# Graph attention, layer 1: two waits moved from the VectorE selection to the ScalarE Relu of the same step

**Profiler page.** How to read it: one execution, slowest core, us unless ns; L and a number is a source line. 1 busy time by engine, 2 the same in 40 slices (tenths; PEclk the granted TensorE clock), 3 DMA queues, 4 the chain that set the end, 5 groups by cost and what they waited for, 6 DMA issues and landing times.

```text
span 2034.7 us, 28504 instructions
## 1 busy us (share of the span) xinstructions
PE 1873.2 (92%) x10817; PEld 588.1 (29%) x10817; DVE 1757.7 (86%) x1454; ACT 1406.3 (69%) x1518; POOL 1135.3 (56%) x1045
## 2 busy tenths in 40 slices
PE   5999999833999999999999999999999999999963
PEld 3333333630222222222222222222222222222233
DVE  4889889542999999999999999999999999999968
ACT  2889889311777777777777777777777777777720
POOL 0000000002777777777777777777777777777710
PEclk9999999655999999999999999999999999999988
DMA  7878774006221313122121312222121213211141
GB/s 226 281 254 285 258 258 140 11 18 120 62 78 48 78 47 78 51 72 74 52 78 47 78 47 78 52 73 77 48 78 47 78 48 78 65 60 58 45 151 46
DMA packets 176581, 194.47 MB, mean 96 GB/s; under 512 B 20348, under 2 KB 137084, under 8 KB 175996
## 3 DMA queue, kind: packets, MB, share of 16 engines
q1 hardware_dynamic: 151776, 165.50, 27.7%
q10 hardware_dynamic: 24668, 27.14, 4.0%
HBM read 164.68 MB, written 27.92 MB: 95 GB/s over the span
## 4 chain that ended last, share of the span: by engine, by line
PE 71%; DVE 3%; ACT 1%; SPq 1%; DMA 1%; issue 0%; DVEq 0%
PE l_ps L1469 51%; PE l_ps L1445 16%; PE l_ps L1455 4%; DVE o L1570 1%; DVE y L1609 1%; SPq L1207 1%; ACT l_ps L1334 1%; DMA i_table<-i_rows 0%; ACT acc_sb L1311 0%; DMA sums_in<-acc_t 0%; PE fin_ps L1560 0%; DMA acc_t<-acc_sb 0%; ACT xw_pair L1324 0%; SPq L1146 0%; DVE mean L1579 0%
## 5 line engine op out<-in xcount | busy, mean ns | idle before, releaser
L1400 DVE COPY_PREDICATED t_tile<-code_tile,l_ps 128x1024 f32<-128x1024 int8 x1024 | 1339.1, 1310 | 139.8 <-PE l_ps L1455 39.1
L1252 POOL TENSOR_SCALAR t_tile<-r_rows_sb,tau_f 128x1024 f32<-128x1024 f32 x1024 | 1129.0, 1114 | 395.2 <-PE l_ps L1469 333.7
L1334 ACT ACTIVATE l_ps<-l_ps 128x1024 f32<-128x1024 f32 x1024 | 1032.4, 1008 | 401.8 <-PE l_ps L1445 379.6
L1469 PE MATMUL l_ps<-t_tile,xw_pair 128*64 128x512 f32 x4096 | 1108.4, 620 | 0.0
L1445 PE MATMUL l_ps<-i_table,j_table 12*128 12x512 bf16 x2048 | 398.7, 386 | 43.7 <-DMA i_table<-i_rows 42.6
L1455 PE MATMUL l_ps<-i_table,j_table 6*128 6x512 bf16 x2048 | 398.7, 386 | 4.2 <-ACT l_ps L1334 3.4
L1445 PEld LDWEIGHTS l_ps<-i_table,j_table 12*128 12x128 bf16 x2048 | 96.3, 91 | 875.8 <-issue 478.0
L1469 PEld LDWEIGHTS l_ps<-t_tile,xw_pair 128*64 128x64 f32 x4096 | 203.2, 135 | 234.1 <-issue 232.7
L738 POOL MEMSET x_one<- 128x32 f32 x1 | 0.2, 153 | 368.9 <-POOLq L445 368.9
L528 ACT ACTIVATE code_t<-tp 128x2048 int8<-128x2048 bf16 x64 | 120.2, 1878 | 38.4 <-PE tp L591 36.5
L497 DVE SCALAR_TENSOR_TENSOR t<-code_t,dense 128x1024 f32<-128x1024 int8 x96 | 114.6, 1222 | 32.6 <-ACT code_t L528 32.3
(11 more groups left out here) (160 smaller groups left out, 484.5 us busy)
## 6 DMA issues: line engine op xcount, KB each, us to landing
raw<-in_adj SPq DMA_DIRECT2D x32, 2048.0 KB, 9.1
code_tile<-codes_t SPq DMA_DIRECT2D x512, 128.0 KB, 2.3
codes_t<-code_t ACTq DMA_DIRECT2D x64, 256.0 KB, 4.1
r_rows_sb<-r_rows SPq DMA_DIRECT2D x32, 512.0 KB, 10.8
acc_t<-acc_sb ACTq DMA_DIRECT2D x16, 512.0 KB, 10.2
sums_in<-acc_t SPq DMA_DIRECT2D x16, 512.0 KB, 5.7
j_table<-j_rows SPq DMA_DIRECT2D x4, 288.0 KB
xT_sb<-in_xT SPq DMA_DIRECT2D x1, 1024.0 KB, 15.3
```

The costliest lines, as they stand in the source:

```text
L1252: nc.gpsimd.tensor_scalar(t_tile[:, n % T_TILES, e, :], r0_rows[:, v % 2, e, :], NEVER, g.tau_f[:, jt, h:h + 1], ALU.min, ALU.max).then_in ...
L1334: nc.scalar.activation(half, half, ACT.Relu, scale=-1.0).then_inc(rectified, 1)
L1400: nc.vector.copy_predicated(t_tile[:, n % T_TILES, e, :], code_tile[:, n % CODE_TILES, :], slot[s % SLOTS1].rearrange("p c k -> p (c k)")) ...
L1469: last = nc.tensor.matmul(acc[e * F:(e + 1) * F, c, :], xw_pair[:, q % 2, jt, e, :], t_tile[:, n % T_TILES, e, c * BANK:(c + 1) * BANK], s ...
```

**Old kernel.**

| | before |
|---|---|
| measured, median of 3 runs | 2035.72 us (2033.67 to 2036.85) |
| profiled execution: own time / span | 2036.44 us / 2034.7 us |
| granted TensorE clock, mean | 0.959 |
| TensorE busy | 1873.2 us (92%) |
| VectorE busy | 1757.7 us (86%) |
| ScalarE busy | 1406.3 us (69%) |
| GpSimd busy | 1135.3 us (56%) |
| stretch 1000 to 1300 us: TensorE / VectorE / ScalarE / GpSimd busy | 298.76 / 276.03 / 228.60 / 232.42 us |
| granted clock in that stretch | 1.00 |

**Reference program.**

```python
x = _layernorm(x + _L0_gnn_ref(x, adj, W, a))
# layer 1: 8 heads of 64
S1 = jnp.einsum('id,kdh->ikh', Q, A1)          # rows i
S2 = jnp.einsum('jd,kdh->jkh', K, A2)          # rows j
kidx = jnp.clip(edges, 0, nb - 1)
e = S1[rows[:, None], kidx] + S2[rows[None, :], kidx]
valid = (edges >= 0)[..., None]
e = jnp.where(valid, leaky_relu(e, 0.2), 0.0)
attn = jax.nn.softmax(e, axis=1)
out = jnp.einsum('ijh,jhd->ihd', attn, Vh).reshape(n, h * d)
x = _layernorm(x + out @ Pw + Pb)
```

**Change tried.** In each step VectorE no longer waits for the base of the step and, in the first step of a tile, for its codes. ScalarE waits for both before the step's Relu. The selection still waits for the add-back, and the add-back for the Relu.

```diff
@@ scalar, merged()
                 for s in range(STEPS1):
                     n, e, v, jt, q, b = place(s)
+                    if e == 0:
+                        act.wait_ge(codes_in[n % CODE_TILES], 16 * (n // CODE_TILES + 1))
+                    act.wait_ge(base_ready, s + 1)
                     act.wait_ge(filled, s + 1)
                     half = slot[s % SLOTS1].rearrange("p c k -> p (c k)")
                     nc.scalar.activation(half, half, ACT.Relu, scale=-1.0).then_inc(rectified, 1)
@@ vector, merged()
                 for s in range(STEPS1):
                     n, e, v, jt, q, b = place(s)
-                    dve.wait_ge(base_ready, s + 1)
-                    if e == 0:
-                        dve.wait_ge(codes_in[n % CODE_TILES], 16 * (n // CODE_TILES + 1))
                     dve.wait_ge(topped, s + 1)
                     nc.vector.copy_predicated(t_tile[:, n % T_TILES, e, :], code_tile[:, n % CODE_TILES, :],
                                               slot[s % SLOTS1].rearrange("p c k -> p (c k)")).then_inc(selected, 1)
```

**After the run.** Run time went up by 2.2%.

| | before | after |
|---|---|---|
| measured median | 2036.28 us (4 runs) | 2081.18 us (4 runs, 2079.52 to 2086.51) |
| ratio | | 1.0224, 95% interval 1.0201 to 1.0248 |
| profiled execution's span | 2034.7 us | 2079.4 us |
| granted TensorE clock, mean | 0.959 | 0.959 |
| start of the first to start of the last Relu of layer 1 | 490.9 to 1946.5, 1455.6 us | 487.7 to 1991.8, 1504.1 us |

The change made the kernel 44.9 us slower. By the last row layer 1 holds all of it: 48.5 us more in 1,024 steps. It began 3.2 us earlier in this execution; that is no effect of the change, as its start moved between 483.3 and 490.9 us over the profiled executions of this document.

A forecast was written before the change was run, and what follows sets the result against it. It took a two-step TensorE and ScalarE ring to bound layer 1; fewer VectorE waits credited nothing, added ScalarE waits 0 us, perhaps 1 us lost, giving 2036.3 us, range 2031 to 2044 us.

The forecast's parts named there:

- What limits layer 1: Layer 1: a two-step ring of TensorE and ScalarE, not VectorE's own rate, sets the pace; 2.82 us, 1.41 us a step.
- VectorE's slack: VectorE in layer 1: selection ends about 0.9 us before its slot is reused, so two fewer waits are credited with nothing.
- The base and the codes come early enough: Layer 1 Relus: base halves are ready 2 and 2.3 us early; codes are loaded eight tiles, 16 steps, ahead.
- Satisfied waits pass in ScalarE's idle 0.42 us: ScalarE before most layer 1 Relus: added waits pass in idle time, 0 us, with perhaps 1 us lost.
- The other side: Layer 1 Relus each start 0.03 us later, waits not hidden: 15 us, 2051 us; chance of over 0.2% slower 0.24.

**Why the prediction was wrong.**

**The main cause.** The kernel went from 2036.28 to 2081.18 us because the order in which the waits are written put ScalarE's last-arriving wait, the one for TensorE's differences, into a separate instruction ahead of the Relu. The Relu then starts 0.51 us (first of the two steps of a tile) or 0.49 us (second step) after its differences begin, where it was 0.43 us. This start lies in the ring that sets the pace of layer 1, two steps long: differences, Relu, add-back, multiply, and the next differences but one. The ring went from 2.822 to 2.905 us, and 512 times 0.083 us is 42 of the 48.5 us by which layer 1 grew; the other 6 us lie outside the steady rings, most of them in the first 64 of its 1,024 steps, and are not explained. With the wait for the differences written first and the same base and codes waits after it, the kernel took 2036.62 us, beside 2033.64 us of the kernel before run with it.

**What limits layer 1: right.** The prediction read the pace as a ring of TensorE and ScalarE of 0.43 + 1.06 + 0.32 + 1.01 = 2.82 us for two steps, although TensorE looks busy for nearly the whole stretch. The runs bear it out. Each change of the first term, from the differences to the Relu, came back in full in the two steps: 2.88 us where the Relu came after 0.49 us, 2.90 and 2.91 us where the later of two Relus came after 0.51 us. After the change the times from one start of differences to the next alternate between 1.57 and 1.34 us (1299.91, 1301.48 and 1302.82 us), so 1.34 us is possible for TensorE, and the rest of the 1.41 us before was the ring's.

**VectorE's slack: right.** It said that shorter handling on VectorE is worth nothing, since the selection ends about 0.9 us before its slot is wanted. VectorE did gain. With its waits moved away and ScalarE's order mended, its selection starts 0.04 us after the modelled end of the add-back, in the median step; in the kernel before it was 0.14 us in first steps and 0.11 us in second ones. With that gain and ScalarE's order mended, the kernel was not faster than before.

**The base and the codes come early enough: right.** With both waited for on ScalarE, but after the differences in the source, the Relu starts at its old 0.43 us. And the loss appears without any wait for base or codes: with the kernel before and one wait more on ScalarE, satisfied since before layer 1 and written ahead of the differences' in every step, the time was 2066.65 us.

**Satisfied waits pass in ScalarE's idle 0.42 us: this step failed.** The prediction put the added waits at 0 us, because ScalarE is idle for 0.42 us before most Relus and could pass them then, before the differences arrive. They can be passed so: with the wait for the differences written first, the separate waits pass almost 1 us before the differences start, while the Relu before still runs, and do not even need the idle time. In the change as made the built program turns the written order round. The first-written wait stays on the Relu and the later ones, the differences' wait among them, stand in the instruction ahead, so the handing on to the Relu begins only when the differences are there: the instruction ahead starts 0.43 us after them and the Relu 0.06 to 0.08 us later. Nothing of it fits into the idle time, which is over by then, and the term put at 0 us cost 42 us over 512 rings. The waits were there in the diff; where each one lands was not asked, though VectorE had its waits in the same arrangement before the change.

The Trainium skill, "Perfetto Trace Analysis", section "Identifying Dependency Chains", says that an instruction that waits on several engines may have EventSemaphore instructions, with the additional wait conditions, inserted ahead of it. The trace agrees, with 1,024 of them at the line of the differences' wait, 17 to 38 ns each. The Trainium skill, same page, section "Sequencer-only Instruction (DRAIN, etc)", has the record of an instruction that the sequencer handles alone begin when its waits are satisfied. The traces agree, if the EventSemaphore is taken as one: its record begins 0.428 us after the differences where it waits for them, and almost 1 us before them where it does not.

**The other side was named, with its size too small.** The prediction gave as the strongest way to a slower kernel that passing the waits is not hidden and each Relu starts 0.03 us later, 0.015 us a step, 2051 us. That the delay is not hidden, and that a two-step ring takes one delay for two steps, was right; why it is not hidden, the place of the late wait, was not said. The 0.03 us were mis-sized: it was 0.06 us with one wait more and 0.08 us with two, which by the same sum is 31 and 42 us. They had no row behind them, and the range, to 2044 us, did not reach even this 2051 us.

**What to carry to other kernels.**

Where an instruction waits for several things, write the wait that comes last first, so that it stays on the instruction, and look in the built program where each wait landed; early waits in an instruction of their own then passed for next to nothing here. The late wait in a separate instruction was free on VectorE, which had slack (taking it away there made nothing faster), and cost its full length on ScalarE, inside the ring that sets the pace. Find that ring by summing start-to-start times over as many steps as it spans: delaying one of two interleaved rings, in half of the steps only, cost 42.3 us, where delaying both cost 44.9 us.

**What the runs showed that was not expected.**

A wait that had long been satisfied cost 33.0 us over 1,024 steps (2033.64 to 2066.65 us), by its place in the source. A second added wait made the Relu's delay grow from 0.06 to 0.08 us, though all it did was to put one satisfied wait beside that for the differences in the same separate instruction: the record of this instruction is 38 ns long with two waits and 17 ns with one, and the Relu starts 45 ns after its end in both cases. VectorE paid more for the same arrangement in the kernel before, 0.07 us with one wait in the separate instruction and 0.10 us with two.

What stays open is the 3 us that the kernel with the order turned round still lies above the kernel before (interval 1.0001 to 1.0026). Its median time of two steps is the same 2.822 us, so they are not in the steady ring. In its profiled execution layer 1 is 3.2 us longer, all of it in the first visit (98.4 us against 95.2 us by the starts of the differences; the other 15 visits take 1360.6 us in both), much as the changed kernel has 3.5 us more there beside its longer rings; but that execution was as a whole 4.9 us shorter than the profiled one of the kernel before (2031.54 against 2036.44 us). So this does not explain the medians, and no run was made to find the 3 us.
